# Second layer: eight heads share one transposed block of maxima and of weighted values, second scores five pairs behind the first

**Trace summary.** How to read it: one execution, slowest core, us unless ns; L and a number is a source line. 1 busy time by engine, 2 the same in 40 slices (tenths; PEclk the granted TensorE clock), 3 DMA queues, 4 the chain that set the end, 5 groups by cost and what they waited for, 6 DMA issues and landing times. The chain is left out here.

```text
span 2799.8 us, 76539 instructions
## 1 busy us (share of the span) xinstructions
PE 2430.5 (87%) x30232; PEld 1813.6 (65%) x30232; DVE 1929.2 (69%) x5770; ACT 1681.0 (60%) x3663; POOL 943.5 (34%) x948
## 2 busy tenths in 40 slices
PE   6858999996889999999999999999997668999964
PEld 6745677774556666666666666666565548999943
DVE  5556544444567677767677767767664599999988
ACT  3434555553445555555655655555653498999997
POOL 3325200003242444335442444334422172111167
PEclk9959999997899999999999999999998699999997
DMA  7201355552000000000000000000000015666511
GB/s 214 39 13 41 109 157 157 149 157 87 11 15 12 17 10 15 12 17 10 18 15 12 17 10 16 12 15 8 13 14 7 1 52 176 194 201 200 186 43 52
DMA packets 104304, 175.17 MB, mean 63 GB/s; under 512 B 16272, under 2 KB 73744, under 8 KB 103824
## 3 DMA queue, kind: packets, MB, share of 16 engines
q1 hardware_dynamic: 94608, 153.20, 18.3%
q0 software_dynamic: 8192, 16.79, 2.1%
q10 hardware_dynamic: 1152, 0.27, 0.0%
HBM read 130.50 MB, written 26.74 MB: 56 GB/s over the span
## 5 line engine op out<-in xcount | busy, mean ns | idle before, releaser
L2046 POOL TENSOR_TENSOR l_qk_raw<-l_qk_raw,l_rot 128x512 f32<-128x512 f32 x128 | 162.1, 1266 | 659.5 <-DVE l_ssm L2337 656.1
L257 PE MATMUL bank<-l_kT,l_qT 32*128 32x128 f32 (+1 forms) x3072 | 356.9, 351 | 8.5 <-DVE l_qm L1382 7.3
L257 PE MATMUL bank<-l_qm,l_kT 32*128 32x128 f32 (+1 forms) x3072 | 352.4, 348 | 0.0
L2078 ACT ACTIVATE l_probsT<-bank 128x768 f32<-128x768 f32 x256 | 207.6, 811 | 225.4 <-PE bank L257 225.2
L276 DVE TENSOR_REDUCE l_tops<-bank 128x2 f32<-128x256 f32 (+1 forms) x384 | 196.8, 512 | 146.2 <-PE bank L257 144.1
L893 POOL DMA_INDIRECT back<-sorted_y,pos x128 | 125.4, 980 | 378.6 <-DMA sorted_y<-l_y_tile 347.8
L2752 DVE RECIPROCAL l_rden<-l_den 128x256 f32<-128x256 f32 x128 | 223.9, 1749 | 29.0 <-ACT l_den L2663 28.5
L277 DVE TENSOR_REDUCE l_tops<-bank 128x2 f32<-128x512 f32 (+1 forms) x384 | 227.8, 593 | 0.0
L257 PEld LDWEIGHTS bank<-l_kT,l_qT 32*128 32x128 f32 x3072 | 207.0, 191 | 17.5 <-DVE l_qm L1382 9.9
L2047 POOL TENSOR_TENSOR l_rinv<-l_ssm,w_neg_half 128x8 f32<-128x8 f32 x128 | 211.7, 1654 | 0.0
L257 PEld LDWEIGHTS bank<-l_qm,l_kT 32*128 32x128 f32 x3072 | 204.4, 189 | 0.0
(11 more groups left out here) (362 smaller groups left out, 6772.0 us busy)
## 6 DMA issues: line engine op xcount, KB each, us to landing
l_expert<-in_experts SPq DMA_DIRECT2D x72, 768.0 KB, 4.2
l_expert<-in_experts SPq DMA_DIRECT2D x72, 578.0 KB, 3.5
l_x_tile<-sorted_x SPq DMA_DIRECT2D x144, 64.0 KB, 4.1
sorted_y<-l_y_tile SPq DMA_DIRECT2D x144, 64.0 KB, 3.8
l_v_half<-l_v SPq DMA_DIRECT2D x32, 264.0 KB, 3.2
sorted_x<-x_all SPq DMA_DIRECT2D x18, 256.0 KB, 4.2
l_v_half<-l_v SPq DMA_DIRECT2D x32, 132.0 KB, 3.2
l_x<-in_x SPq DMA_DIRECT2D x8, 256.0 KB, 5.1
```

The source lines that it names most:

```text
L257: lasts.append(pe.matmul(bank[:, at:at + n * P], lhs[:, c * P:(c + 1) * P], rhs[:, x0 * P:(x0 + n) * P], start=False, stop=(i == 1), skip_ ...
L2046: pool.tensor_tensor(whole, whole, rot[:, :], ALU.add).then_inc(rinv_ready[l], 1)
L2078: Bt.took(act.activation(probsT[:, (j // 2) % 2, 2 * (j % 2):2 * (j % 2) + 2, :], two[:, :, 0:AW], ACT.Exp), rd, use)
```

**Timings so far.**

| | us |
|---|---|
| median of 3 runs | 2804.76 |
| the runs | 2801.93, 2804.76, 2811.17 |
| span of the profiled execution | 2799.8 |
| TensorE busy in the span | 2430.5 (87%) |
| VectorE busy | 1929.2 (69%) |
| ScalarE busy | 1681.0 (60%) |
| GpSimd busy | 943.5 (34%) |
| mean granted TensorE clock | 0.949 of full speed |

**Computes.**

```python
qkv = x @ w_in + b_in
q, k, v = (heads(t) for t in jnp.split(qkv, 3, axis=-1))          # [B, 16, L, 8]
scores = jnp.einsum('bhqd,bhkd->bhqk', q, k) / math.sqrt(dh)
scores = scores + alibi_bias(H, L, scores.dtype)[None]             # causal: -inf above the diagonal
attn = jax.nn.softmax(scores, axis=-1)
out = jnp.einsum('bhqk,bhkd->bhqd', attn, v)
out = out.transpose(0, 2, 1, 3).reshape(B, L, D)
return out @ w_out + b_out
```

**Patch.** Eight heads (an octet, two groups) share one transposed block. The first group's maxima go to row `ROW_M` of each slot, the second's to the row behind it, and one pair of transposes turns both; two `scalar_tensor_tensor` then select each group's row by a column of constants and add it to its queries. The weighted values of both groups add up in one block: the second group's weights are read half a slot earlier, so that its values land 16 rows further on. One copy, one pair of transposes, one reciprocal and two products serve the octet. `v1`, `bv1` and `out1` are put in the order of heads that this needs. Since the maxima of four pairs are needed first, the second scores are five pairs behind; `probsT` has three places, and the stage has one step more.

```diff
@@ TensorE's products
+def pe_values_eight(pe, bank, vs, pt_of, way):
+    for k in range(2):
+        for i in (1, 0):
+            n, at, c, x0 = placed(way["parts_t"])[i]
+            for j in range(GH):
+                first = (2 * j + k) * SLOT - k * HALF
+                last = pe.matmul(bank[SLOT * j:SLOT * (j + 1), x0 * P:(x0 + n) * P], vs[:, c, first:first + SLOT],
+                                 pt_of(k)[:, j, at:at + n * P], start=(k == 0 and i == 1), stop=(k == 1 and i == 0),
+                                 skip_group_check=True)
+    return last
@@ order of the steps
-    LAST = NB + 8
+    LAST = NB + 9
...
-        probsT = sb("probsT", [P, 2, GH, AW])
+        probsT = sb("probsT", [P, 3, GH, AW])
...
         def maxima_of(n):
-            return n - 1 if n % 2 == 0 and pair(n - 1) else None
+            return n // 4 - 1 if n % 4 == 0 and pair(n - 1) else None
+
+        def values_of(n):
+            return (n - 9) // 4 if n % 4 == 1 and pair(n - 6) else None
 
         def sums_of(n):
-            return n - 5 if n % 2 == 0 and pair(n - 5) else None
-
-        def values_of(n):
-            return n - 4 if n % 2 == 1 and pair(n - 4) else None
+            return (n - 10) // 4 if n % 4 == 2 and pair(n - 7) else None
...
         def turned_of(n):
-            return n // PAIRS - 1 if n % PAIRS == 5 and n > PAIRS else None
+            return (n - 15) // PAIRS if n % PAIRS == 7 and n >= 15 else None
 
         def out_of(n):
-            return n // PAIRS - 1 if n % PAIRS == 7 and n > PAIRS else None
+            return (n - 16) // PAIRS if n % PAIRS == 0 and n >= 16 else None
@@ TensorE
-                if pair(n - 3):
-                    C.wait_taken(pe, ("maxima", (n - 3) // 2 * 2 + 1))
+                if pair(n - 5):
+                    C.wait_taken(pe, ("maxima", (n - 5) // 4))
...
-            def weighted(n):
-                Bt.wait_taken(pe, n)
-                of, gi, _, place = of_pair(n)
-                b = C.fill(pe, ("values", n))
-                C.filled(pe_values_four(pe, b, vs[:, of % 2, :, :, :], probsT[:, place, :, :], FORWARD,
-                                        range(GH * gi, GH * gi + GH)), ("values", n))
+            def weighted(o):
+                Bt.wait_taken(pe, 4 * o + 3)
+                of, half = of_octet(o)
+                b = C.fill(pe, ("values", o))
+                heads = slice(half * OCTET * SLOT, (half + 1) * OCTET * SLOT)
+                C.filled(pe_values_eight(pe, b, vs[:, of % 2, :, heads], lambda k: probsT[:, (2 * o + k) % 3, :, :], FORWARD),
+                         ("values", o))
@@ VectorE
             def maxima(n):
-                _, _, half, place = of_pair(n)
+                _, gi, half = of_pair(n)
                 two = A.read(dve, n)
-                to = tops[:, place, :, 2 * half:2 * half + 2, ROW_M]
+                to = tops[:, n // 4 % 2, :, 2 * half:2 * half + 2, ROW_M + gi % 2]
                 A.took(dve_max_two(dve, two, to, FORWARD), n)
 
-            def queries_less_maxima(n):
-                of, gi, _, place = of_pair(n)
-                b = C.read(dve, ("maxima", n))
-                C.took(dve.tensor_tensor(qm[:, place, :], qT[:, of % 2, gi, :], b[:, 0:S], ALU.subtract), ("maxima", n))
+            def queries_less_maxima(o):
+                of, half = of_octet(o)
+                b = C.read(dve, ("maxima", o))
+                for k in range(2):
+                    last = dve.scalar_tensor_tensor(out=qm[:, k, :], in0=b[:, 0:S], scalar=g.slots[:, LESS + k:LESS + k + 1],
+                                                    in1=qT[:, of % 2, 2 * half + k, :], op0=ALU.mult, op1=ALU.add)
+                C.took(last, ("maxima", o))
...
+            def normalised(o):
+                half = of_octet(o)[1]
+                b = C.read(dve, ("sums", o))[:, 0:S].rearrange("p (c h s) -> p c h s", c=NC, h=OCTET)
+                dve.reciprocal(rrow[:, o % 2, :, :], b[:, :, :, DH]).then_inc(rrow_ready, 1)
...
@@ constants
-    al[:, :, ROW_M, :] = 1.0
+    al[:, :, ROW_M:ROW_M + 2, :] = 1.0
```

More of the change, by code:

```diff
@@ L38 @@
 SLOT_CONSTS = SUB + 2 * SUB + 1
+LESS = SLOT_CONSTS
+HALF = SLOT // 2
+OCTET = 2 * GH
 class Chain:
@@ L1049, in layer1 @@
         kT = sb("kT", [P, 2, NT, S])
-        vs = sb("vs", [P, 2, NC, NH, SLOT])
+        vs = sb("vs", [P, 2, NC, NH * SLOT])
         tops = sb("tops", [P, 2, NC, GH, SLOT])
-        probsT = sb("probsT", [P, 2, GH, AW])
+        probsT = sb("probsT", [P, 3, GH, AW])
         sumsT = sb("sumsT", [P, S])
-        rrow = sb("rrow", [P, 2, NC, GH])
+        rrow = sb("rrow", [P, 2, NC, OCTET])
         on = sb("on", [P, NC, D])
@@ L1060, in of_pair, with of_octet @@
         def of_pair(n):
-            return n // PAIRS, n % PAIRS // 2, n % 2, n // 2 % 2
+            return n // PAIRS, n % PAIRS // 2, n % 2
+        def of_octet(o):
+            return o // 2, o % 2
         def rows_of(n):
@@ L1128, in scores @@
                 if pair(n):
-                    b, gi, _, _ = of_pair(n)
+                    b, gi, _ = of_pair(n)
                     two = A.fill(pe, n)
@@ L1133, in scores @@
                              for i, rows in enumerate(rows_of(n))]
-                if pair(n - 3):
[L1135 to L1139, removed]
+                if pair(n - 5):
+                    b, gi, _ = of_pair(n - 5)
+                    two = Bt.fill(pe, n - 5)
+                    masks += [(two[:, i, 0:AW], rows, g.mask_anti) for i, rows in enumerate(rows_of(n - 5))]
+                    jobs += [(two[:, i, :], kT[rows, b % 2, gi // SUB, :], qm[rows, gi % 2, :], FORWARD["parts_t"])
+                             for i, rows in enumerate(rows_of(n - 5))]
                 pe_masks(pe, g, masks)
-                if pair(n - 3):
-                    C.wait_taken(pe, ("maxima", (n - 3) // 2 * 2 + 1))
+                if pair(n - 5):
+                    C.wait_taken(pe, ("maxima", (n - 5) // 4))
                 if jobs:
@@ L1146, in scores, with maxima, sums @@
                     A.filled(lasts[1], n)
[L1147 to L1152, removed]
+                if pair(n - 5):
+                    Bt.filled(lasts[-1], n - 5)
+            def maxima(o):
+                A.wait_taken(pe, 4 * o + 3)
+                b = C.fill(pe, ("maxima", o))
                 for c in range(NC):
-                    last = pe.transpose(b[:, c * P:(c + 1) * P], tops[:, of_pair(n)[3], c, :, :].rearrange("p h s -> p (h s)"),
+                    last = pe.transpose(b[:, c * P:(c + 1) * P], tops[:, o % 2, c, :, :].rearrange("p h s -> p (h s)"),
                                         g.ident[:, :])
[L1156 to L1160, removed]
+                C.filled(last, ("maxima", o))
+            def sums(o):
+                C.wait_taken(pe, ("values", o))
+                b = C.fill(pe, ("sums", o))
                 for c in range(NC):
                     last = pe.transpose(b[:, c * P:(c + 1) * P], sumsT[:, c * P:(c + 1) * P], g.ident[:, :])
-                C.filled(last, ("sums", n))
-            def weighted(n):
-                Bt.wait_taken(pe, n)
-                of, gi, _, place = of_pair(n)
-                b = C.fill(pe, ("values", n))
-                C.filled(pe_values_four(pe, b, vs[:, of % 2, :, :, :], probsT[:, place, :, :], FORWARD,
-                                        range(GH * gi, GH * gi + GH)), ("values", n))
+                C.filled(last, ("sums", o))
+            def weighted(o):
[5 more added lines that the diff above has]
+                         ("values", o))
             def project(part):
@@ L1218, in transposed_output @@
                 b = C.fill(pe, ("oT", of))
-                C.wait_taken(pe, ("sums", PAIRS * of + PAIRS - 1))
+                C.wait_taken(pe, ("sums", 2 * of + 1))
                 for c in range(NC):
@@ L1298, in probabilities, with sums @@
             def probabilities(n):
-                _, _, half, place = of_pair(n)
+                half = of_pair(n)[2]
                 two = Bt.read(act, n)
[L1301 to L1305, removed]
+                Bt.took(act.activation(probsT[:, n // 2 % 3, 2 * half:2 * half + 2, :], two[:, :, 0:AW], ACT.Exp), n)
+            def sums(o):
+                b = C.read(act, ("values", o))
+                C.took(act.activation(sumsT[:, :], b[:, 0:S], ACT.Copy), ("values", o))
             def take_x(t):
@@ L1327, in _ @@
             for n in range(LAST):
-                if pair(n - 3):
-                    probabilities(n - 3)
+                if pair(n - 5):
+                    probabilities(n - 5)
                 if part_of(n) and part_of(n)[0] == "q":
@@ L1347, in _ @@
             dve.memset(tops[:, :, :, :, :], 0.0)
-            dve.memset(vs[:, :, :, :, :], 0.0).then_inc(setup_done, 1)
+            dve.memset(vs[:, :, :, :], 0.0).then_inc(setup_done, 1)
             dve.wait_ge(setup_done, 1)
-            dve.memset(vs[:, :, :, :, DH], 1.0)
+            for i in range(2):
```

(21 more changed lines are left out.)

**Effect.** Run time stayed within half a per cent, up by 0.49%.

| | before | after |
|---|---|---|
| median | 2804.8 us | 2819.1 us |
| runs | 2801.9 to 2811.2 | 2815.1 to 2823.1 |
| ratio after / before | | 1.0049, 95% interval 1.0035 to 1.0062 |
| span of the profiled execution | 2799.8 us | 2817.9 us |
| TensorE busy | 2430.5 us | 2419.5 us |

A forecast was written before the change was run, and what follows sets the result against it. TensorE was taken as the limit beside the expert tiles, a ring of TensorE scores and VectorE maxima earlier. Terms -13 + 12 + 7 + 3 = +9 us gave 2813.5 us, range 2797 to 2824.

The forecast's parts named there:

- -13 us: Later stretch beside the expert tiles: TensorE work saved, 0.64 us per eight heads over about 20 octets.
- +12 us: Later stretch: new TensorE waiting for the bank the next expert tile needs, as its cover goes, over 10 batches.
- +7 us: Earlier stretch: later second scores and doubled values in one step overrun the score and maxima ring, over 11 octets.
- +3 us: Drain at the stage's end: two pairs deeper with one more step, adding 3 us.
- 1.2 us a batch: Beside the expert tiles: new TensorE waiting per batch after 0.78 us moved away and three times 0.22 us removed.
- 0.64 us per octet: TensorE saving per eight heads: two pairs of transposes at 0.22 us and one 0.20 us gap behind a value block.
- +0.65 us per octet: Earlier stretch: loss from second scores awaiting two 0.41 us subtractions and 1.56 us of values following instead of 0.78.
- way to the other side: Beside the tiles: bank waits don't grow as VectorE and ScalarE arrive earlier; about 2794 us; chance 0.18 of faster.
- 0.78 us for 16 products: Weighted values: TensorE time of one group's 16 value products, kept by the change in one run of twice that.

**Why the direction of the prediction was right and the sizes of its terms were not.**

The forecast was 2813.5 us (2797 to 2824), slower; the kernel took 2819.1 us against 2804.8, a ratio of 1.0049 (1.0035 to 1.0062). The forecast's sum was -13 us for TensorE work removed beside the expert tiles, +12 us given back there as waiting, +7 us in the earlier stretch, +3 us in the drain. In what follows a batch is the eight steps of one sequence, 0 to 7; the earlier stretch is the batches before the first expert tile, the later one those beside the tiles. Where TensorE has room, a step takes 2.16 us: that is the ring in which TensorE fills the one double block of first scores and VectorE reduces it to maxima.

**The main cause.** Sharing blocks among eight heads (an octet) removes TensorE work from steps whose length isn't TensorE's sum, and adds it to steps where it counts; and the shared maxima make TensorE wait for subtractions that come late. By itself the deeper pipeline is a gain: with only the second scores moved from three to five pairs behind (and values, sums and output with them) the kernel took 2800.9 us, ratio 0.9982 (0.9972 to 0.9993). Adding the shared maxima to that raised the ratio to 1.0022, adding the shared values instead to 1.0004, and both are the change, 1.0049: +11 and +6 us, together 17 of the 19 us (0.0067 of 2804.8) that separate the change from the depth alone. By the intervals of the ratios each of these differences is known to about 4 us. That they nearly add up is in part chance: by the traces they do beside the tiles (-0.4 and +7.9 us, +7.5 for both), and in the first two batches they don't (+4.3 and 0.0, +6.5 for both).

- *The shared maxima* cost where the ring of scores and maxima sets the pace. Four pairs must be finished before the transposes, so the two subtractions (0.87 us together, before 0.41 for one) fall in the last step before they are needed. With the maxima alone shared at depth five a batch of the earlier stretch took 20.37 us against 18.83: step 4 grew from 2.47 to 3.56 us, with TensorE waiting 1.0 us for the subtractions, and step 0 from 3.19 to 3.65, with a longer wait ahead of the output product whose releaser the profile doesn't name. In the changed kernel TensorE waits 1.24 us where VectorE's key work stands in front. Beside the tiles a batch was the same to 0.01 us with or without them: the saved transposes were worth nothing there.
- *The shared values* cost beside the expert tiles. With groups of four the values stand in steps 1, 3, 5 and 7 of eight. In step 3 they lie in the shadow of ScalarE's reading of the query projection, and in step 7, if it has no tile, in the slack of the ring (that step takes 2.16 us with them and without). Shared at depth five, the step 3 and step 7 products move to steps 1 and 5, which grow from 3.80 to 4.45 us each, while step 3 stays at 4.95. By the intervals with the values alone shared, at the same depth, steps 0, 1, 5 and 7 change by -0.18, +0.65, +0.65 and -0.59 us where step 7 has a tile, and without the last term where it has none. That is +0.6 and +1.1 us a batch, 32.5 to 33.1 and 33.1 to 34.2.

**-13 and +12 us beside the tiles: the saving right, the waiting too small.** The projections of the next sequence and the first product of an expert tile share one PSUM bank. The forecast said that the removed work comes back as TensorE's waiting for that bank behind the query projection, 1.2 us a batch. Over the nine whole batches beside the tiles, before and after:

```profile
core 0: us, PE busy (x) PEld busy (x) DVE busy (x) ACT busy (x) POOL busy (x), PEclk, DMA share, GB/s
323.03:621.05 298.02, 281.68 (x4258) 222.56 (x4259) 139.05 (x406) 170.06 (x459) 0.00 (x0) 1.00 0.51 154
```

```profile
329.54:633.17 303.63, 270.27 (x4186) 215.95 (x4187) 135.96 (x352) 165.55 (x441) 0.00 (x0) 1.00 0.51 151
```

TensorE is busy for 11.4 us less, which is the forecast's saving (0.64 us per octet, 11.5 us over 18), and not busy for 17.0 us more, where the forecast's 1.2 us a batch gives 10.8. So the term that was mis-sized is the +12: the nine batches came to +5.6 us instead of about -1. In the batches whose step 7 has a tile the idle time did grow by 1.2 us (1.89 to 3.09) and the length stayed the same; in the others it grew by 2.4 us (1.83 to 4.19) and the batch by 1.1 us. Besides the projections' steps the forecast should have looked at the step without a tile, where the removed products had been free too. The mechanism is borne out twice. The wait of the expert product for ScalarE's reading of the query projection rose from 7.7 to 17.9 us between 370 and 640 us; with the query projections moved to the steps of the values that wait vanished, the nine batches fell from 303.6 to 292.8 us and the kernel from 2819.1 to 2811.2, the rest being lost in the earlier stretch. And with the maxima alone shared the wait rose from 7.6 to 10.5 us while the batches kept their length: there the saved work turned into waiting and nothing else.

**+7 us in the earlier stretch: near in size by luck, wrong in what it is made of.** The forecast gave +0.65 us per octet everywhere in it, for late subtractions and twice the values in one step. Measured are +4.1 us in the first two batches, +0.3 in the three steady ones and +2.2 in the one where the first expert tile is awaited. A steady batch takes 19.85 us against 19.74, +0.05 per octet: the late subtractions do cost (20.37 against 18.83 with the depth alone), but the depth gives back 0.9 us a batch (18.83 against 19.74) and the shared values at this depth another 0.9 (17.90), and the forecast had the depth only as a cost. At depth three it would have been near: with the values alone shared there, steps 3 and 7 grew by 0.65 us each. What the stretch lost in its first two batches, 46.5 us against 42.4, it lost at a lower granted clock. The window from 214 to 229 us, before and after:

```profile
core 0: us, PE busy (x) PEld busy (x) DVE busy (x) ACT busy (x) POOL busy (x), PEclk, DMA share, GB/s
214.00:229.00 15.00, 12.89 (x275) 8.07 (x275) 8.94 (x27) 6.92 (x12) 8.57 (x9) 1.00 0.13 41
```

```profile
214.00:229.00 15.00, 11.12 (x182) 6.63 (x182) 6.82 (x16) 4.05 (x5) 6.70 (x7) 0.72 0.09 28
```

In the changed kernel TensorE is busy for less of that window, with waits for the subtractions and the maxima between its products, and part of them run at 1.2 instead of 2.4 GHz. At depth five the same window has a clock of 1.00 with nothing shared, 0.98 with the values shared and 0.76 with the maxima shared, and the two batches took 40.0, 40.0 and 44.3 us; 3.1 of these 4.3 us is what two steady batches cost as well (1.54 us each), so there the clock is the smaller part. Nor does a low clock need the shared maxima: with the values alone shared at depth three the window has 0.77 and the two batches took 47.5 us. Idle products in the first twelve steps of the changed kernel made the first batch longer (23.9 to 25.2 us) and the second, at a clock of 1.00 from 220 us on, shorter (22.7 to 20.5), 0.8 us in all. How the 4.1 us divide between the clock and the waits themselves stays open. Another 2.2 us are in the batch where the first expert tile is awaited; TensorE waits there 1.35 us for the tile's rows before and 2.78 us after. The length of that batch varies from kernel to kernel (20.2 to 26.4 us in eight), and no run isolated it.

**+3 us in the drain: half of it.** Measured +6.6 us. The depth alone costs 3.6, near the forecast. The other 3.0 come with the sharing, which the term left out (+3.2 with the maxima alone shared, +2.3 with the values; the two overlap). The largest piece to be seen is the last octet's block of 32 recorded products, which can only start after the last probabilities and runs at the half clock, beside the block of the octet ahead of it, at full clock:

```profile
665.60 1.51 PE L284 MATMUL bank<-l_probsT,l_vs 128*32 128x256 f32 x32
...
673.50 0.20 PEld L284 LDWEIGHTS bank<-l_probsT,l_vs 128*32 128x32 f32 x8 [1.64 <-ACT l_probsT L1323]
673.50 2.79 PE L284 MATMUL bank<-l_probsT,l_vs 128*32 128x256 f32 x32 [0.92 <-ACT l_probsT L1323]
```

Before, the last block has 16 recorded products and takes 0.86 us at full clock. With idle products in the pauses of the changed kernel's drain the clock stayed at 1.00 and the drain was 2.4 us shorter.

Two numbers of the forecast don't hold as worked out. Its way to the other side put the time at 2794 us, but -13, +7 and +3 give 2802; 2794 needs the +7 gone as well. And its 0.78 us for 16 products is read up to the next load, so it holds the 0.20 us gap that is also counted as saved: 16 more products in a step cost 0.65 us here. The total came out 5.6 us under the measured time; that it lay in the range rests on the range being wide, not on each term being right.

**What to carry to other kernels.**

Before work is taken off the busiest engine, ask step by step what sets the length of the step it stands in: an engine that is 94% busy on average had steps here in which a block of products (0.65 us elsewhere) and a pair of transposes (0.22 us) were free, and removing them there returned nothing while the same products added elsewhere cost in full. When an edit joins a deeper pipeline with larger blocks, time the two apart; here one gained 5 us and the other lost 19. Of a batched result ask when its last input is ready, since the whole block waits for it and is then needed at once.

**What the runs showed of the hardware.**

In the changed kernel TensorE's granted clock fell to half within the drain although the profile has no wait of its products longer than 0.92 us before it: after waits of 0.55 and 0.92 us the windows show 0.69 and then 0.50.

```profile
670.00:673.00 3.00, 1.67 (x18) 0.94 (x16) 0.00 (x0) 1.17 (x2) 2.33 (x3) 0.69 0.24 57
673.00:676.00 3.00, 2.50 (x32) 1.38 (x32) 0.00 (x0) 0.45 (x1) 2.15 (x3) 0.50 0.18 44
```

With four idle fp32 transposes in each step of the drain the same windows show 1.00. The Trainium skill, "TensorE: Matmul & The Clock Gate", section "What's actually happening", says that the gate follows how busy the array has been recently; the two drains agree with that, with TensorE busy for 1.67 us of the first window without the idle transposes and for all 3.00 us with them. A block of 32 recorded products took 2.79 us at the lower level and 1.51 us at the higher.
